# An eight-core attention and feed-forward kernel: weight splits of GpSimd and ScalarE placed elsewhere in their lists, and a fold cut in two

## The chip, the cores and the metric

The kernel runs on all 8 cores of one Trainium2 chip. Each core takes 4 of the 32 sequences (256 tokens, as two tiles of 128 tokens, called tile 0 and tile 1) through the whole model, with no exchange between cores. The metric is the device time of the slowest core in microseconds (us), as a median over runs. TensorE is called PE, and its weight loads PEld; VectorE is DVE, ScalarE is ACT, GpSimd is POOL, SyncE is SP.

## The reference

Four residual blocks, each on a normalised x of width 256:

```python
x = x + L0_xattn(layernorm(x), ctx, ...)   # 16 heads, 4 KV groups, rms-normed and rotated q and k, own keys causal
x = x + L0_ffn(layernorm(x), factors, bias)   # sum over 8 factor matrices / sqrt(8) + bias
x = x + L1_xattn(layernorm(x), ctx, seg, ...) # latent attention: kv_c = kv @ W_kvc, q_c = q @ W_dq, 16 heads, window of 8 keys
x = x + L1_ffn(layernorm(x), ...)             # below
```

The last block, from which the folded weights of this case come:

```python
attn = attention(rmsnorm(x, ln1_w), Wq, Wk, Wv, Wo)      # 16 heads of 16
mod  = 0.1 * tanh(attn @ A)                              # rank 16
h    = rmsnorm(x, ln2_w)
gate = silu(h @ W_in.T + mod * (h @ A) @ B)
out  = x + (gate * (h @ W_up.T)) @ W_down.T
```

Since attn is used only through attn @ A, the kernel folds Wv, Wo and A into one matrix `wu` before it is needed.

## The kernel before

Every engine has a list of calls written out by hand, in order, and waits on semaphores that count finished steps of the others. There is no scheduler: what stands behind a call in an engine's list waits until that call is done. PE's list ends last, and PE has work in almost every part of the span.

The layers follow each other. Attention 0 runs in units of one tile and one group of heads (units 0 to 7), attention 2 (the reference's L1_xattn) in units 8 to 11 of 8 heads, attention 3 (of the last block) in units 12 to 15, then the up, gate and down products. `transpose_x(layer, t)` makes the transposed input of a layer for tile t, which depends on the norm chain of that tile: `add_out` or `add_ffn` on DVE, `norm_stats` on DVE, `rstd_of(layer, t)` on POOL, `norm_x(layer, t)` on DVE (L916, writes `xn`), the transposes on PE (L1322), and the copy `x_high(layer, t)` on ACT (L536, writes `xT_f`).

The stretch around the change is the end of attention 0 for tile 1, and the start of attention 2 for tile 0:

- `queries2(i)` on PE makes queries for 4 heads of attention 2. ACT's `nope(i)` (L674) copies a part, DVE's `rope2(i)` (L1052 to L1054) rotates another, POOL's `rope_add2(i)` (L397) adds it, PE's `transpose_q2(i)` (L1479) transposes it into the bank `qT_ps`, and ACT's `queries2T(i)` (L682) copies that out. `scores2(w)` (L1491, L1495) needs the copies 2w and 2w+1.
- A softmax unit v then goes `max1(v)` on DVE (L985, L988), `exp1(v)` on ACT (L605), `invert1(v)` on DVE (L994, L996), `normalize(v)` on POOL (L373), `transpose_probs(v)` on PE (L1349), `probs_out(v)` on ACT (L611), `attend2` on PE (L1509).
- `fold_g` on PE and ACT makes `g_sb`, `spread_g` on DVE (L1071) spreads it into `gx`, and `fold_u` on PE (L1439) makes the values' weights in the bank `n_ps`. ACT's `fold_u_out` (L692) writes them to `wu`. First use of `wu` is `values3(0)` in attention 3.
- The weights of up and gate are split into a high and a low part: ACT's `gate_weights(k)` (L726, k = 0 to 3, 128x1024 each) makes the high part, POOL's `gate_weights(k)` (L416, k = 0 to 7, 128x512 each) the low part. The up products wait for four of POOL's eight, the gate products for all. Both are used after attention 2.
- POOL's `norm_weights(c)` (L408, L409) scales weights of attention 3. It waits for the transfer of `mod_w`, as `clear_b` (L402) ahead of it does. SP holds back the transfers of `wb` and of the down weights until `clear_b` has counted `wmul_done` to one.

PE's banks matter too: `transpose_x(1, 1)` writes half of `n_ps`, and must wait until what lay there before is read.

Of the kernel before, what the change touches and what calls it, by code (L numbers as in the profile page):

```python
# [21 lines left out]
P = 128  # L22
D = 256
CK = D // P
# [34 lines left out]
ACT = mybir.ActivationFunctionType  # L59
# [58 lines left out]
def program(nc, dram):  # L118
    with ExitStack() as ctx:
# [3 lines left out]
        s = {n: ctx.enter_context(nc.semaphore(n)) for n in SEMAPHORES}  # L123
# [22 lines left out]
        wv, gx = columns(mod_w, 3 * CK * D, [CK, D]), kv_arena("gx", 2048, [P, CK, HH, RA])  # L146
        wu = kv_arena("wu", 2560, [P, CK, D])
# [30 lines left out]
        ln12, quarter = small[:, 0:2 * CK].rearrange("p (k c) -> p k c", k=2), small[:, 2 * CK:]  # L178
# [149 lines left out]
        def _(pool):  # L328
# [12 lines left out]
            def rstd_of(layer, t):  # L341
                if layer == 0:
                    pool.wait_ge(s["halves_done"], 1)
                pool.wait_ge(of("var_done", t), layer + 1)
                pool.tensor_tensor(rstd[:, t:t + 1], var[:, t:t + 1], minus_half[:, 0:1], ALU.pow).then_inc(of("rstd_done", t), 1)
# [24 lines left out]
            def normalize(v, blocks):  # L370
                pool.wait_ge(s["inv_done"], v + 1)
                p = prob[:, v % 2].rearrange("p (b k) -> p b k", b=blocks)
                pool.tensor_tensor(p, p, along(s_inv[:, v % 2, 0:blocks], 2, 512 // blocks), ALU.mult).then_inc(s["pn_done"], 1)  # L373
# [8 lines left out]
            def add_bias(t):  # L382

                pool.wait_ge(of("xn_done", t), 2)
                pool.wait_ge(s["seg_in"], 32)
                pool.tensor_tensor(xres[:, t], xres[:, t], bias[:], ALU.add).then_inc(of("bias_done", t), 1)
# [5 lines left out]
            def rope_add2(i):  # L392
                heads = slice(4 * (i % 2), 4 * (i % 2) + 4)
                pool.wait_ge(s["rope2_done"], i + 1)
                if i >= 2:
                    pool.wait_ge(s["tr2_ready"], i - 1)
                pool.tensor_tensor(qf[:, heads, KC:], q2c[:, heads], q2s[:, heads], ALU.add).then_inc(s["add2_done"], 1)  # L397

            def clear_b():

                pool.wait_ge(s["mod_in"], 16)
                pool.memset(wb[:], 0.0).then_inc(s["wmul_done"], 1)  # L402

            def norm_weights(c):

                pool.wait_ge(s["mod_in"], 16)
                pool.wait_ge(s["late_in"], 3 * 16)
                pool.tensor_tensor(wa_s[:, c], wa[:, c], along(ln12[:, 1, c], 1, RA), ALU.mult)  # L408
                pool.tensor_tensor(wqk_s[:, :, c], wqk[:, :, c], along(along(ln12[:, 0, c], 1, 2), 2, D), ALU.mult  # L409
                                   ).then_inc(s["wmul_done"], 1)  # L410

            def gate_weights(k):

                row, cols = (k // 2 + CK) % (2 * CK), slice(k % 2 * FH, (k % 2 + 1) * FH)
                pool.wait_ge(s["wghi_done"], k // 2 + 1)
                pool.tensor_tensor(wg_lo[:, row, cols], wg_raw[:, row, cols], wg_hi[:, row, cols].bitcast(F32), ALU.subtract  # L416
                                   ).then_inc(s["wglo_done"], 1)
# [5 lines left out]
            def add_y(t):  # L423
                pool.wait_ge(of("xn_done", t), 4)
                pool.tensor_tensor(xres[:, t], xres[:, t], xn[:, t], ALU.add).then_inc(of("y_added", t), 1)
# [43 lines left out]
            normalize(7, 4)  # L469
            rstd_of(2, 0)  # L470
            clear_b()
            rope_add2(0)
            rope_add2(1)
            norm_weights(0)
            gate_weights(0)
            rope_add2(2)
            gate_weights(1)
            norm_weights(1)
            rstd_of(1, 1)
            rope_add2(3)  # L480
            gate_weights(2)
            add_bias(1)
            gate_weights(3)
            normalize(8, 8)
            rstd_of(2, 1)
            gate_weights(4)
            normalize(9, 8)
            gate_weights(5)
            rope_add2(4)
            rope_add2(5)  # L490
            rope_add2(6)
            gate_weights(6)
            rstd_of(3, 0)
            rrms_of(0)
            rope_add2(7)
            add_y(0)
            gate_weights(7)
            normalize(10, 8)
            normalize(11, 8)
            down_low(0)  # L500
            normalize(12, 8)
# [11 lines left out]
        def _(act):  # L513
# [150 lines left out]
            def compressed_high(t):  # L664
                act.wait_ge(of("qc_ready", t), 1)
                act.activation(qcT_hi[:, t], n_half(t)[0:QC, 0:P], ACT.Copy).then_inc(of("qchi_done", t), 1)

            def nope(i):

                b = i % 2  # L670
                act.wait_ge(s["q2_ready"], i + 1)
                if i >= 2:
                    act.wait_ge(s["tr2_ready"], i - 1)
                act.activation(qf[:, 4 * b:4 * b + 4, 0:KC], q_ps[b].rearrange("p (h n) -> p h n", n=P)[:, :, 0:KC], ACT.Copy  # L674
                               ).then_inc(s["nope_done"], 1)

            def queries2T(i):
                w, b = i // 2, i % 2
                act.wait_ge(s["tr2_ready"], i + 1)

                act.wait_ge(s["s_ready"], U1 + max(w - 1, 0))
                act.activation(q2T[:, w % 2, 4 * b:4 * b + 4].rearrange("p h t -> p (h t)"), qT_ps[:], ACT.Copy).then_inc(s["q2t_done"], 1)  # L682
# [3 lines left out]
                act.activation(g_sb[:], n_ps[:, 0:CK * RA].rearrange("p (c r) -> p c r", c=CK), ACT.Copy).then_inc(s["gfold_done"], 1)  # L686

            def fold_u_out():
                act.wait_ge(s["job_ready"], 11)
                act.wait_ge(s["late_in"], 3 * 16)  # L690
                for c in range(CK):
                    last = act.activation(wu[:, c], n_ps[:, c * D:(c + 1) * D], ACT.Copy, scale=ln12[:, 0, c:c + 1])  # L692
                last.then_inc(s["wu_done"], 1)

            def queries3(t):
# [27 lines left out]
            def gate_weights(k):  # L723
                row = (k + CK) % (2 * CK)
                act.wait_ge(s["wg_in"], 32)
                act.activation(wg_hi[:, row], wg_raw[:, row], ACT.Copy).then_inc(s["wghi_done"], 1)  # L726
# [97 lines left out]
            attention0_out(7)  # L824
            nope(2)
            queries2T(0)
            fold_u_out()
            queries2T(1)
            gate_weights(1)
            nope(3)  # L830
            queries2T(2)
            gate_weights(2)
            x_high(1, 1)
            exp1(8)
            queries2T(3)
            gate_weights(3)
            probs_out(8)
            exp1(9)
            x_high(2, 1)
            attention_out(8)  # L840
            compressed_high(1)
            nope(4)
            probs_out(9)
            nope(5)
# [412 lines left out]
        def _(pe):  # L1257
# [53 lines left out]
            def transpose_x(layer, t):  # L1311

                if layer == 0:
                    pe.wait_ge(s["ident_in"], 16)
                if layer == 1:
                    pe.wait_ge(s["wn_done"] if t == 0 else s["wu_done"], 4 if t == 0 else 1)
                if layer == 3:
                    pe.wait_ge(of("qclo_done", 1) if t == 0 else of("ha_done", 0), 1)
                pe.wait_ge(of("xn_done", t) if layer < 3 else of("yh_done", t), layer + 1 if layer < 3 else 1)
                src = xn if layer < 3 else yh  # L1320
                for c in range(CK):
                    last = pe.transpose(x_bank(layer, t)[:, c * P:(c + 1) * P], src[:, t, c * P:(c + 1) * P], ident[:])  # L1322
                last.then_inc(of("xT_ready", t), 1)
# [107 lines left out]
                        last = pe.matmul(n_ps[:, c * RA:(c + 1) * RA], wof[:, i, c * P:(c + 1) * P], wa[:, i], start=i == 0, stop=i == CK - 1)  # L1431
                last.then_inc(s["job_ready"], 1)

            def fold_u():
                pe.wait_ge(s["gx_done"], 1)

                for c in range(CK):
                    for i in range(CK):
                        last = pe.matmul(n_ps[:, c * D + i * P:c * D + (i + 1) * P], wv[:, i, c * P:(c + 1) * P],  # L1439
                                         gx[:, i].rearrange("p h r -> p (h r)"), start=True, stop=True)  # L1440
                last.then_inc(s["job_ready"], 1)

            def ffn0(t):
# [27 lines left out]
            def transpose_q2(i):  # L1471
                pe.wait_ge(s["nope_done"], i + 1)
                pe.wait_ge(s["add2_done"], i + 1)
                if i:
                    pe.wait_ge(s["q2t_done"], i)
                else:
                    pe.wait_ge(s["qt_done"], NC)
                for h in range(4):
                    last = pe.transpose(qT_ps[:, h * P:(h + 1) * P], qf[:, 4 * (i % 2) + h], ident[:])  # L1479
                last.then_inc(s["tr2_ready"], 1)  # L1480
# [248 lines left out]
            attend0(7)  # L1729
            queries2(2)  # L1730
            transpose_q2(0)
            fold_u()
            project_out0(7)
            transpose_q2(1)
            queries2(3)
# [3 lines left out]
            transpose_q2(3)  # L1739
            ffn0(1)  # L1740
            scores2(1)
            transpose_probs(8)
            attend2(0)
            transpose_x(2, 1)
            compress(1)
# [142 lines left out]
```

## Time and profile before

| | |
|---|---|
| median of 3 runs | 176.54 us (176.07 to 176.76) |
| time of the profiled execution | 176.11 us |
| its span, slowest core (core 7) | 174.1 us; all cores 172.7 to 174.1 |
| outside the span | 2.0 us |
| PE busy | 154.4 us (89% of the span) |
| PE weight loads busy | 114.4 us (66%) |
| DVE, ACT, POOL busy | 98.9, 97.6, 88.4 us (57%, 56%, 51%) |
| slices 35 and 36 of 40 | granted PE clock 0.7 and 0.8 of full speed, all others 0.9 or more |

The span runs from the first to the last instruction of the core. PE is the busiest engine; its times without work are short and lie between 85 and 120 us and near 153 us. In a timeline, one row merges instructions of a kind; the count of PE's rows (x8 for four matmuls in float32) is that of the hardware's passes. An idle time in square brackets names the engine and the operation that ended it. A row without brackets followed its predecessor at once.

### The profile page before, as it was taken

To read this page: it belongs to the slowest core of one execution; us is meant where nothing else is said; L and a number is where in the kernel's file an instruction comes from. 1 tells how busy PE (TensorE), PEld (TensorE's weight loads), DVE (VectorE), ACT (ScalarE), POOL (GpSimd) and SP (SyncE) were. 2 spreads that over 40 slices of the span, in tenths; PEclk is the share of its full clock that TensorE was granted. 3 is DMA by queue.
4 is the path that set the end of the run, shared out by engine and by line. 5 is a ranking of instruction groups with operands and counts; after the bars stand their busy time and mean duration, and the time that the engine had idled before them with its cause. 6 is when DMAs were issued, how large, how long until landed. Compare 5 with 4: busy or idle time off the path is not lost. (4 is left out here: it accounts for less than half of the span.)

```text
span 174.1 us, 3220 instructions; the slowest of 8 cores (172.7 to 174.1 us)
## 1 busy us (share of the span) xinstructions
PE 154.4 (89%) x1072; PEld 114.4 (66%) x1072; DVE 98.9 (57%) x224; ACT 97.6 (56%) x309; POOL 88.4 (51%) x96
## 2 busy tenths in 40 slices
PE   0495999889998999999899977998999989979993
PEld 0232444566786778998688655777777776666893
DVE  1534268895799465233435676359545723777670
ACT  2323767898686775586336565355764368253320
POOL 1244273659689667966309997368252830060000
PEclk9999999999999999999999999999999999978999
DMA  7799998099814203399580000000000000000000
GB/s 159 233 304 325 304 351 195 16 362 324 282 45 126 60 2 108 101 258 297 168 252 9 4 2 0 0 6 0 4 0 0 4 0 0 4 0 0 0 32 32
DMA packets 5615, 19.02 MB, mean 109 GB/s; under 512 B 1040, under 2 KB 1744, under 8 KB 4832
## 3 DMA queue, kind: packets, MB, share of 16 engines
q1 hardware_dynamic: 5456, 18.76, 35.7%
q8 instruction: 9, 0.15, 0.3%
q10 hardware_dynamic: 144, 0.07, 0.1%
q14 instruction: 6, 0.05, 0.1%
HBM read 18.56 MB, written 0.26 MB: 108 GB/s over the span
## 5 line engine op out<-in xcount | busy, mean ns | idle before, releaser
L373 POOL TENSOR_TENSOR prob<-prob,s_inv 128x512 f32<-128x512 f32 x16 | 17.0, 1065 | 23.5 <-DVE s_inv L996 19.6
L352 POOL TENSOR_TENSOR rs<-ms,minus_half 128x4 f32<-128x4 f32 x12 | 13.4, 1117 | 11.9 <-DVE ms L939 11.7
L562 ACT ACTIVATE sq<-q_ps 128x128 f32<-128x128 f32 x48 | 12.6, 281 | 6.8 <-PE q_ps L1267 3.3
L611 ACT ACTIVATE probT<-t_ps 128x512 f32<-128x512 f32 x16 | 9.5, 596 | 12.2 <-PE t_ps L1349 12.1
L1375 PE MATMUL out_ps<-wo,att 128*128 128x256 f32 x64 | 15.2, 381 | 0.0
L360 POOL TENSOR_TENSOR qr<-qc,qs 128x512 f32<-128x512 f32 x10 | 12.7, 1266 | 4.8 <-DVE qs L963 4.8
L1375 PEld LDWEIGHTS out_ps<-wo,att 128*128 128x128 f32 x64 | 11.5, 190 | 1.6 <-issue 0.4
L598 ACT ACTIVATE prob<-s_ps,s_bias 128x128 f32<-128x128 f32 x32 | 11.3, 376 | 1.2 <-DVE s_bias L971 1.1
L397 POOL TENSOR_TENSOR qf<-qc,qs 128x256 f32<-128x256 f32 x8 | 6.0, 752 | 10.8 <-DVE qs L1054 10.8
L952 DVE TENSOR_TENSOR qn<-q_ps,rs 128x512 f32<-128x512 f32 x12 | 8.2, 687 | 5.7 <-POOL rs L352 4.7
L1349 PE MATMUL t_ps<-ident,prob 128*128 128x128 f32 x64 | 9.9, 277 | 1.6 <-POOL prob L373 1.6
L562 ACT ACTIVATION_READ_ACCUMULATOR sq<-q_ps 128x1 f32 x48 | 10.2, 212 | 0.0
L416 POOL TENSOR_TENSOR wg_lo<-wg_raw,wg_hi 128x512 fp32r<-128x512 f32 x8 | 10.2, 1269 | 0.0
L961 DVE TENSOR_TENSOR qc<-qn,cos_w 128x512 f32<-128x512 f32 x10 | 9.3, 934 | 1.2 <-POOL qr L360 0.9
L1277 PE MATMUL q_ps<-wq,xT_f 128*128 128x512 f32 x20 | 9.5, 598 | 0.2 <-DVE qn L952 0.2
L1349 PEld LDWEIGHTS t_ps<-ident,prob 128*128 128x128 f32 x64 | 7.4, 140 | 3.3 <-POOL prob L373 1.9
L380 POOL TENSOR_TENSOR fsum<-fsum,fac 128x512 f32<-128x512 f32 x7 | 9.1, 1295 | 0.0
L605 ACT ACTIVATE prob<-sq 128x512 f32<-128x512 f32 x8 | 5.0, 631 | 7.0 <-DVE sq L988 6.9
L1336 PEld LDWEIGHTS s_ps<-keysT,qT 128*128 128x128 f32 x64 | 8.1, 191 | 0.7 <-issue 0.5
L1336 PE MATMUL s_ps<-keysT,qT 128*128 128x128 f32 x64 | 8.5, 276 | 0.0
L1361 PE MATMUL o_ps<-probT,vals 128*128 128x256 f32 x32 | 8.4, 385 | 0.0
L994 DVE TENSOR_REDUCE s_sum<-prob 128x8 f32<-128x512 f32 x8 | 5.5, 685 | 5.0 <-ACT prob L605 5.0
(230 smaller groups left out, 411.1 us busy)
## 6 DMA issues: line engine op xcount, KB each, us to landing
mla_v<-in_mla_v SPq DMA_DIRECT2D x1, 2560.0 KB, 14.0
wq<-in_wq SPq DMA_DIRECT2D x4, 512.0 KB, 13.4
wo<-in_wo SPq DMA_DIRECT2D x4, 512.0 KB, 17.0
fac<-in_factors SPq DMA_DIRECT2D x7, 256.0 KB, 2.6
mla_q<-in_mla_q SPq DMA_DIRECT2D x1, 1280.0 KB, 5.4
mod_w<-in_mod_w SPq DMA_DIRECT2D x1, 1024.0 KB, 8.5
wg_raw<-in_w_upT SPq DMA_DIRECT2D x1, 1024.0 KB, 10.8
wg_raw<-in_w_inT SPq DMA_DIRECT2D x1, 1024.0 KB, 13.0
```

Of the source, the lines that this page charges most:

```text
L352: pool.tensor_tensor(rs[:, j % 2], ms[:, j % 2], minus_half[:, 0:G], ALU.pow).then_inc(s["rs_done"], 1)
L360: pool.tensor_tensor(qr[:, n % 2], qc[:], qs[:], ALU.add).then_inc(s["radd_done"], 1)
L373: pool.tensor_tensor(p, p, along(s_inv[:, v % 2, 0:blocks], 2, 512 // blocks), ALU.mult).then_inc(s["pn_done"], 1)
L416: pool.tensor_tensor(wg_lo[:, row, cols], wg_raw[:, row, cols], wg_hi[:, row, cols].bitcast(F32), ALU.subtract).then_inc(s["wglo_done"], 1)
L562: last = act.activation(sq[:, g], q_ps[j % 2][:, g * HD:(g + 1) * HD], ACT.Square, accum_out=ss[:, j % 2, g:g + 1])
L598: last = act.activation(prob[:, b, k * P:(k + 1) * P], s_ps[:, k * P:(k + 1) * P], ACT.Exp, bias=s_bias[:, b, k:k + 1], accum_out=s_sum[:, ...
L611: act.activation(probT[:, v % 2], t_ps[:], ACT.Copy).then_inc(s["pt_done"], 1)
L961: dve.tensor_tensor(qc[:], qn[:, j % 2], along(cos_w[:, k], 1, G), ALU.mult)
L1277: last = pe.matmul(q_ps[j % 2], xT_f[:, c, t], wks[:, c] if kind == "s" else wq[:, g, c], start=c == 0, stop=c == CK - 1)
L1336: pe.matmul(s_ps[:, k * P:(k + 1) * P], qT[:, b, q, 2 * h:2 * h + 2].rearrange("p h t -> p (h t)"), keysT[:, SPT * t + q, g], start=k == 0 ...
L1349: last = pe.transpose(t_ps[:, k * P:(k + 1) * P], prob[:, v % 2, k * P:(k + 1) * P], ident[:])
L1375: last = pe.matmul(out_ps[:, t * D:(t + 1) * D], att0[:, u % 2, h], wo[:, g * HPG + h], start=g == 0 and h == 0, stop=g == G - 1 and h == ...
```

## The change

The change touches the lists of POOL, ACT and PE, and `fold_u`:

- POOL: both `norm_weights` move from behind the first `rope_add2` calls to the place right behind `clear_b`. The low parts 0 to 7 of the gate and up weights are placed anew: 3, 6 and 7 stand later than before, and `add_bias(1)` stands ahead of 2.
- ACT: `fold_u_out`, and the high parts 1, 2 and 3, stand later. `nope(3)` now stands ahead of the high part 1, `x_high(1, 1)`, `exp1(8)` and `queries2T(3)` ahead of the high part 2.
- PE: `fold_u` is now two calls of one half each, behind `scores2(1)` and behind `transpose_probs(8)`. They write the bank `qT_ps` and wait for `queries2T(3)`. `transpose_q2(4)`, the next to write that bank, waits for `wu_done`. `transpose_x(1, 1)` no longer waits for `wu_done` but for `gfold_done`.

```diff
--- before.py
+++ after.py
@@ -469,33 +469,33 @@
             normalize(7, 4)
             rstd_of(2, 0)
             clear_b()
+            norm_weights(0)
+            norm_weights(1)
             rope_add2(0)
             rope_add2(1)
-            norm_weights(0)
             gate_weights(0)
+            gate_weights(1)
             rope_add2(2)
-            gate_weights(1)
-            norm_weights(1)
             rstd_of(1, 1)
             rope_add2(3)
+            add_bias(1)
             gate_weights(2)
-            add_bias(1)
-            gate_weights(3)
             normalize(8, 8)
             rstd_of(2, 1)
+            gate_weights(3)
+            normalize(9, 8)
             gate_weights(4)
-            normalize(9, 8)
             gate_weights(5)
             rope_add2(4)
             rope_add2(5)
             rope_add2(6)
-            gate_weights(6)
             rstd_of(3, 0)
             rrms_of(0)
             rope_add2(7)
             add_y(0)
+            gate_weights(6)
+            normalize(10, 8)
             gate_weights(7)
-            normalize(10, 8)
             normalize(11, 8)
             down_low(0)
             normalize(12, 8)
@@ -686,10 +686,10 @@
                 act.activation(g_sb[:], n_ps[:, 0:CK * RA].rearrange("p (c r) -> p c r", c=CK), ACT.Copy).then_inc(s["gfold_done"], 1)
 
             def fold_u_out():
-                act.wait_ge(s["job_ready"], 11)
+                act.wait_ge(s["job_ready"], 12)
                 act.wait_ge(s["late_in"], 3 * 16)
                 for c in range(CK):
-                    last = act.activation(wu[:, c], n_ps[:, c * D:(c + 1) * D], ACT.Copy, scale=ln12[:, 0, c:c + 1])
+                    last = act.activation(wu[:, c], qT_ps[:, c * D:(c + 1) * D], ACT.Copy, scale=ln12[:, 0, c:c + 1])
                 last.then_inc(s["wu_done"], 1)
 
             def queries3(t):
@@ -824,21 +824,21 @@
             attention0_out(7)
             nope(2)
             queries2T(0)
-            fold_u_out()
             queries2T(1)
+            nope(3)
             gate_weights(1)
-            nope(3)
             queries2T(2)
-            gate_weights(2)
             x_high(1, 1)
             exp1(8)
             queries2T(3)
-            gate_weights(3)
+            gate_weights(2)
             probs_out(8)
             exp1(9)
             x_high(2, 1)
             attention_out(8)
             compressed_high(1)
+            fold_u_out()
+            gate_weights(3)
             nope(4)
             probs_out(9)
             nope(5)
@@ -1313,7 +1313,7 @@
                 if layer == 0:
                     pe.wait_ge(s["ident_in"], 16)
                 if layer == 1:
-                    pe.wait_ge(s["wn_done"] if t == 0 else s["wu_done"], 4 if t == 0 else 1)
+                    pe.wait_ge(s["wn_done"] if t == 0 else s["gfold_done"], 4 if t == 0 else 1)
                 if layer == 3:
                     pe.wait_ge(of("qclo_done", 1) if t == 0 else of("ha_done", 0), 1)
                 pe.wait_ge(of("xn_done", t) if layer < 3 else of("yh_done", t), layer + 1 if layer < 3 else 1)
@@ -1431,13 +1431,12 @@
                         last = pe.matmul(n_ps[:, c * RA:(c + 1) * RA], wof[:, i, c * P:(c + 1) * P], wa[:, i], start=i == 0, stop=i == CK - 1)
                 last.then_inc(s["job_ready"], 1)
 
-            def fold_u():
+            def fold_u(c):
                 pe.wait_ge(s["gx_done"], 1)
-
-                for c in range(CK):
-                    for i in range(CK):
-                        last = pe.matmul(n_ps[:, c * D + i * P:c * D + (i + 1) * P], wv[:, i, c * P:(c + 1) * P],
-                                         gx[:, i].rearrange("p h r -> p (h r)"), start=True, stop=True)
+                pe.wait_ge(s["q2t_done"], 4)
+                for i in range(CK):
+                    last = pe.matmul(qT_ps[:, c * D + i * P:c * D + (i + 1) * P], wv[:, i, c * P:(c + 1) * P],
+                                     gx[:, i].rearrange("p h r -> p (h r)"), start=True, stop=True)
                 last.then_inc(s["job_ready"], 1)
 
             def ffn0(t):
@@ -1471,6 +1470,8 @@
             def transpose_q2(i):
                 pe.wait_ge(s["nope_done"], i + 1)
                 pe.wait_ge(s["add2_done"], i + 1)
+                if i == 4:
+                    pe.wait_ge(s["wu_done"], 1)
                 if i:
                     pe.wait_ge(s["q2t_done"], i)
                 else:
@@ -1729,7 +1730,6 @@
             attend0(7)
             queries2(2)
             transpose_q2(0)
-            fold_u()
             project_out0(7)
             transpose_q2(1)
             queries2(3)
@@ -1739,7 +1739,9 @@
             transpose_q2(3)
             ffn0(1)
             scores2(1)
+            fold_u(0)
             transpose_probs(8)
+            fold_u(1)
             attend2(0)
             transpose_x(2, 1)
             compress(1)
```

POOL from `clear_b` on, before; L402 is `clear_b`, L397 `rope_add2`, L408 and L409 `norm_weights`, L416 `gate_weights`, L345 `rstd_of`:

```order
L402 MEMSET wb 128x1024
L397 TENSOR_TENSOR qf<-qc,qs 128x4x64 x2
L408 TENSOR_TENSOR wa_s<-late 128x16
L409 TENSOR_TENSOR wqk_s<-mod_w,late 128x2x256
L416 TENSOR_TENSOR wg_lo<-wg_raw,wg_hi 128x512
L397 TENSOR_TENSOR qf<-qc,qs 128x4x64
L416 TENSOR_TENSOR wg_lo<-wg_raw,wg_hi 128x512
L408 TENSOR_TENSOR wa_s<-late 128x16
L409 TENSOR_TENSOR wqk_s<-mod_w,late 128x2x256
L345 TENSOR_TENSOR rstd<-var,minus_half 128x1
```

And after:

```order
L402 MEMSET wb 128x1024
L408 TENSOR_TENSOR wa_s<-late 128x16
L409 TENSOR_TENSOR wqk_s<-mod_w,late 128x2x256
L408 TENSOR_TENSOR wa_s<-late 128x16
L409 TENSOR_TENSOR wqk_s<-mod_w,late 128x2x256
L397 TENSOR_TENSOR qf<-qc,qs 128x4x64 x2
L416 TENSOR_TENSOR wg_lo<-wg_raw,wg_hi 128x512 x2
L397 TENSOR_TENSOR qf<-qc,qs 128x4x64
L345 TENSOR_TENSOR rstd<-var,minus_half 128x1
L397 TENSOR_TENSOR qf<-qc,qs 128x4x64
```

In the second list, L408 and L409 stand twice ahead of the first L397, and nothing of `norm_weights` is left ahead of the L345 of tile 1.

ACT from `queries2T(0)` (L682) to `queries2T(3)` (the last row), before; L692 is `fold_u_out`, L726 `gate_weights`, L674 `nope(3)`:

```order
L682 ACTIVATE q2T<-qT_ps 128x512
L692 ACTIVATE wu<-n_ps,late 128x256 x2
L682 ACTIVATE q2T<-qT_ps 128x512
L726 ACTIVATE wg_hi<-wg_raw 128x1024
L674 ACTIVATE qf<-q_ps 128x4x64
L682 ACTIVATE q2T<-qT_ps 128x512
L726 ACTIVATE wg_hi<-wg_raw 128x1024
L536 ACTIVATE xT_f<-n_ps 128x2x128
L605 ACTIVATE prob<-sq 128x512
L682 ACTIVATE q2T<-qT_ps 128x512
```

And after:

```order
L682 ACTIVATE q2T<-qT_ps 128x512 x2
L674 ACTIVATE qf<-q_ps 128x4x64
L726 ACTIVATE wg_hi<-wg_raw 128x1024
L682 ACTIVATE q2T<-qT_ps 128x512
L536 ACTIVATE xT_f<-n_ps 128x2x128
L605 ACTIVATE prob<-sq 128x512
L682 ACTIVATE q2T<-qT_ps 128x512
L726 ACTIVATE wg_hi<-wg_raw 128x1024
```

L692 is gone from this stretch, and of the two rows L726 ahead of L536 (`x_high(1, 1)`) one is left, now behind L674.

PE from `ffn0(1)` to `transpose_x(2, 1)`, after; L1438 is half of `fold_u`, L1492 and L1496 `scores2(1)`, L1349 `transpose_probs(8)`, L1510 `attend2(0)`:

```order
L1446 MATMUL n_ps<-fsum,xT_f 128x256 x2
L1492 MATMUL s_ps<-seg_mask,ident_b 128x512
L1496 MATMUL s_ps<-keysT,q2T 64x64 x16
L1438 MATMUL qT_ps<-gx,mod_w 128x128 x2
L1349 MATMUL t_ps<-ident,prob 128x128 x4
L1438 MATMUL qT_ps<-gx,mod_w 128x128 x2
L1510 MATMUL o_ps<-probT,vdiag 128x256 x2
L1322 MATMUL n_ps<-ident,xn 128x128 x2
```

The same stretch before, with that file's line numbers, had no such row:

```order
L1447 MATMUL n_ps<-fsum,xT_f 128x256 x2
L1491 MATMUL s_ps<-seg_mask,ident_b 128x512
L1495 MATMUL s_ps<-keysT,q2T 64x64 x16
L1349 MATMUL t_ps<-ident,prob 128x128 x4
L1509 MATMUL o_ps<-probT,vdiag 128x256 x2
L1322 MATMUL n_ps<-ident,xn 128x128 x2
```

Two rows are new in it, one on either side of L1349; the four-fold row of L1439 that stood between the first two `transpose_q2` calls is gone.

## Rows read from the trace of the kernel before

**Rows 1.** First line of the page: span of the slowest core, and of all.
```profile
span 174.1 us, 3220 instructions; the slowest of 8 cores (172.7 to 174.1 us)
```

**Rows 2.** All cores: span, and mean granted TensorE clock.
```profile
core 7: 174.1 us, clock 0.990
```

**Rows 3.** Timeline, PE, 93 to 106: start, duration, engine, line, operation, idle before.
```profile
93.30 1.06 PE L1439 MATMUL n_ps<-gx,mod_w 128*128 128x128 f32 x8
94.19 1.89 PE L1375 MATMUL out_ps<-wo,att 128*128 128x256 f32 x8
...
97.21 0.39 PE L1491 MATMUL s_ps<-seg_mask,ident_b 128*128 128x512 bf16 x1
...
98.61 0.66 PE L1479 MATMUL qT_ps<-ident,qf 128*128 128x128 f32 x4
99.69 0.41 PE L1322 MATMUL n_ps<-ident,xn 128*128 128x128 f32 x2 [0.43 <-DVE xn L916]
...
101.17 1.13 PE L1447 MATMUL n_ps<-fsum,xT_f 128*128 128x256 f32 x4 [0.32 <-ACT xT_f L536]
102.18 0.39 PE L1491 MATMUL s_ps<-seg_mask,ident_b 128*128 128x512 bf16 x1
...
104.34 0.66 PE L1349 MATMUL t_ps<-ident,prob 128*128 128x128 f32 x4 [0.69 <-POOL prob L373]
105.69 1.13 PE L1509 MATMUL o_ps<-probT,vdiag 128*128 128x256 f32 x4 [0.69 <-ACT probT L611]
```

**Rows 4.** Timeline, ScalarE, 94 to 111.
```profile
94.39 0.84 ACT L692 ACTIVATE wu<-n_ps,late 128x256 f32<-128x256 f32 x2
...
99.80 1.05 ACT L726 ACTIVATE wg_hi<-wg_raw 128x1024 fp32r<-128x1024 f32 x1
...
101.01 0.63 ACT L605 ACTIVATE prob<-sq 128x512 f32<-128x512 f32 x1
101.53 0.60 ACT L682 ACTIVATE q2T<-qT_ps 128x512 f32<-128x512 f32 x1
...
110.72 0.38 ACT L674 ACTIVATE qf<-q_ps 128x256 f32<-128x256 f32 x1 [2.22 <-PE q_ps L115]
```

**Rows 5.** Timeline, VectorE, 84 to 103.
```profile
84.63 1.01 DVE L916 TENSOR_SCALAR xn<-xres,mv,rstd 128x256 f32<-128x256 f32 x1 [0.67 <-POOL rstd L345]
...
92.05 0.92 DVE L1071 TENSOR_TENSOR gx<-g_sb,late 128x256 f32<-128x256 f32 x1 [0.18 <-ACT g_sb L686]
...
98.40 0.42 DVE L1052 TENSOR_TENSOR qc<-q_ps,late 128x256 f32<-128x256 f32 x1 [0.99 <-ACT qf L674]
...
99.14 0.40 DVE L916 TENSOR_SCALAR xn<-xres,mv,rstd 128x256 f32<-128x256 f32 x1
...
100.18 0.69 DVE L988 TENSOR_TENSOR sq<-s_ps,s_max 128x512 f32<-128x512 f32 x1
...
102.39 0.20 DVE L996 RECIPROCAL s_inv<-s_sum 128x8 f32<-128x8 f32 x1
```

**Rows 6.** Timeline, GpSimd, 84 to 105.
```profile
84.54 0.95 POOL L402 MEMSET wb<- 128x1024 f32 x1
91.22 1.46 POOL L397 TENSOR_TENSOR qf<-qc,qs 128x256 f32<-128x256 f32 x2 [5.73 <-DVE qs L1054]
92.64 0.40 POOL L408 TENSOR_TENSOR wa_s<-late 128x16 f32<-128x16 f32 x1
...
97.17 0.20 POOL L408 TENSOR_TENSOR wa_s<-late 128x16 f32<-128x16 f32 x1
97.34 1.03 POOL L409 TENSOR_TENSOR wqk_s<-mod_w,late 128x512 f32<-128x512 f32 x1
98.34 0.54 POOL L345 TENSOR_TENSOR rstd<-var,minus_half 128x1 f32<-128x1 f32 x1
...
102.01 1.27 POOL L416 TENSOR_TENSOR wg_lo<-wg_raw,wg_hi 128x512 fp32r<-128x512 f32 x1
103.25 1.03 POOL L373 TENSOR_TENSOR prob<-prob,s_inv 128x512 f32<-128x512 f32 x1
```

## The prediction

> **What bounds the kernel now.** I read the page first, then all cores, then the timeline of each engine between 84 and 120 us, since the change touches only that stretch. The page gives a span of 174.1 us on core 7, with cores between 172.7 and 174.1 [rows 1]. In the timeline PE follows one instruction with the next nearly everywhere; what it waits for in this stretch is small, and always tile 1's: 0.43 us for `xn` of layer 1, 0.32 for its copy on ACT, 0.69 for the first probabilities of attention 2, 0.69 for their copy [rows 3]. The reader should also see what isn't a wait: the `fold_u` row, from 93.30 to the next row's start at 94.19, is 0.89 us of PE work in front of `project_out0(7)`, on which tile 1's norm chain hangs [rows 3]. So the end of the span is set by PE's list, and this stretch is limited by PE work that isn't urgent, and by work on ACT and POOL that stands in front of the chain.
>
> **PE up to scores2(0).** `project_out0(7)` waits for ACT's copy of unit 7, which had come before the fold began, so it starts at 93.30 in place of 94.19. `transpose_q2(1)`, `queries2(3)` and `scores2(0)` follow in PE's order. `scores2(0)` moves from 97.21 to 96.32 [rows 3]. Its other input, `queries2T(1)`, no longer has `fold_u_out` (0.84 us, rows 4) ahead of it on ACT. Step: -0.89 us.
>
> **The layer 1 norm of tile 1.** `rope2(3)` on DVE waits for `nope(3)` on ACT, which waited behind the high part 1. PE starts `scores2(0)` as `queries2(3)` is finished, so `nope(3)` can now start at about 96.40. It takes 0.38 us as its like at 110.72 does [rows 4], and DVE starts 0.05 later: 96.83 in place of 98.40. `xn` follows 0.74 later as before (99.14 less 98.40, rows 5): 97.57, 1.57 earlier. `rstd` must be there by then. It stood right behind `norm_weights(1)` (1.03 us, ending as `rstd` began at 98.34), and now follows the variance, which DVE makes ahead of `rope2(3)`; it takes 0.54 [rows 6], less than the 0.74 of the rotation. PE's transposes come 0.55 after `xn` starts (99.69 less 99.14): 98.12. PE by its own list would be there at 97.72 plus 0.38, the same. Step: -1.57 us, and the wait of 0.43 is gone.
>
> **transpose_q2(3) and ffn0(1).** The former needs the copy `queries2T(2)`: the transposes at 97.72 take 0.66 [rows 3], the copy 0.60 [rows 4], so with the hand-offs it starts at 99.1, and not right behind the `xn` transposes. `x_high(1, 1)` no longer stands behind the high part 2 (1.05 us at 99.80, rows 4), so `ffn0(1)` follows 0.38 behind, at 99.5, and its next instruction could start 1.01 later (102.18 less 101.17), at 100.5.
>
> **scores2(1).** Its other path: `xn` starts at 97.57, DVE's subtraction 1.04 later (100.18 less 99.14) and takes 0.69, ending at 99.30 [rows 5]; `exp1(8)` starts at 99.37 in place of 101.01; `queries2T(3)` 0.52 later, and PE 0.65 after that [rows 3, 4]: 100.54. Both paths agree. Step: 102.18 to 100.54, -1.64.
>
> **The probabilities of unit 8.** From the start of `exp1(8)` to the end of the reciprocal is 1.58 us (102.59 less 101.01), so 100.95 now. POOL took the product only at 103.25, behind a low part of 1.27 that began at 102.01 [rows 6]. Now the rest of its list there (`rope_add2(3)`, `add_bias(1)`, low part 2) ends at about 100.5: the first at 98.5, then 0.73 for the second (half of the pair's 1.46, which has the same tile size) and 1.27. The product runs 1.03 from 101.0 to 102.0. PE is later: `scores2(1)` takes 1.40 to its successor (98.61 less 97.21), so 101.94, then half the fold, 0.45, so `transpose_probs(8)` starts at 102.39 against 104.34. Step: -1.95. The half fold costs 0.3 of path; the other 0.14 lies in what was a wait.
>
> **The second half of the fold** stands where PE waits for the copy of the probabilities: 1.35 us lie between `transpose_probs(8)` and `attend2(0)` (105.69 less 104.34), of which the transposes use 0.38 and the half 0.45. It is free; without that cover it would cost 0.45.
>
> **Behind it** PE's list is unchanged and close to full, so the 1.95 should stay. What was moved there must fit. ACT: `fold_u_out` (0.84) and high part 3 (1.05) stand ahead of `nope(4)`. ACT was idle for 2.22 us there [rows 4], so 1.89 fits with 0.33 over. `transpose_q2(4)` waits for `wu_done`, but stands behind `attend2(1)` in PE's list, and that behind a copy which ACT makes after `nope(4)`. POOL: low parts 3, 6 and 7 stand in or next to waits for DVE, and are used only after attention 2; `rope_add2(2)` now stands behind two low parts rather than one and a `norm_weights`, which gives 92.7 + 2.54 = 95.2, as before. SP's transfers hang on `clear_b`, which hasn't moved. All at nothing.
>
> **norm_weights.** Their four instructions (0.20 and 1.03, twice; rows 6) go into an idle time of 5.73 us before 91.22 [rows 6]. One thing stands against it. `xn` of layer 2, tile 0, at 84.63 took 1.01 in place of the 0.40 at 99.14: it ended just behind POOL's memset of 84.54 to 85.49 [rows 5, 6]. DVE was held by POOL's instruction, and now POOL has four more right behind. PE's next transposes hang on this `xn`. Who goes first when one POOL instruction ends and the next is ready? At 92.68 the second `rope_add2` ended, DVE's `gx` (92.05, 0.92 long) had been held and ended at 92.97, and POOL's `wa_s` at 92.64 took 0.40, where the other one, at 97.17, took 0.20: DVE went first [rows 5, 6]. So I take 0 for it; the bounds are 0 and 2.46 (all four).
>
> The Trainium skill (SBUF — State Buffer, Who interferes with whom) says that a VectorE instruction which uses both of its ports and a GpSimd instruction shut each other out for a whole instruction, whichever starts first. The 1.01 us row agrees. By that alone `xn` would be held again at each new GpSimd instruction that got in first, which is the first rival below; by the row of `gx` it isn't, and the sum stays.
>
> **Sum.** 0.89 + 0.68 + 0.07 + 0.31 = 1.95 us. The profiled execution had 176.11 us, which gives 174.16. It stands 0.43 below the median of the runs, from which the same sum gives 174.59; I forecast 174.4. Bounds of the unknown parts: the fold in two halves in another bank could cost between nothing (gain 2.24) and its whole 0.89 on the path (gain 1.35); ACT's margin of 0.33 could turn into a lateness of as much.
>
> **Rivals.**
>
> *The port goes to POOL.* Place: `xn` at 84.63. It would be held until all four are done, 2.46 us, and the layer 2 input of tile 0 with it, where PE has little else. 176.11 - 1.95 + 2.46 = 176.6; if that wait also lets PE's clock fall, as on core 7 (below), 1.4 more, 178.0: slower. It decides as soon as the hold exceeds 1.95. For it: the 1.01 row. Against: the `gx` and `wa_s` rows. Chance 0.08.
>
> *The chain is gained only in part.* PE gets its 0.89 but tile 1's chain is held by a third thing that the fold or the waits hid, say the copy in front of `transpose_q2(3)`, or ACT's two moved operations in front of `nope(4)`. Then the gain is 0.9 to 1.3: 175.0. For it: ACT's margin is 0.33 us, and that of `rstd` 0.2. Against it: each path worked out above ends within 0.4 us of PE's own, so one of them would have to be late by 0.6. Chance 0.20.
>
> *The clock.* Core 7 has a mean granted clock of 0.990 and the longest span, 1.4 us above the shortest [rows 1, 2]. The slowest core counts. If no core falls, 174.16 - 1.4 = 172.8. Nothing in the change speaks for it, but 1.95 us of shift moves the place. Chance 0.12.
>
> *No effect*, as all of it is given back by a wait in attention 3: 176.1. Against it: PE is nearly full there. Chance 0.05. The forecast keeps 0.55, with 173.7 to 174.8.
>
> **Numbers.** A change of under 0.5% (0.88 us) can't be told from none here, so faster means below 175.66. The forecast, the clock and most of the partial gain are: 0.82. Within 0.5%: no effect, the rest of the partial gain and the milder half of the port, 0.12. Slower, the port with the clock, and what I haven't seen: 0.06. The range goes from the clock's 173.0 to beyond the partial gain, 175.8.
>
> **What would show it.** In the timeline after: `project_out0(7)` right behind `transpose_q2(0)`; `xn` of layer 1, tile 1, at 97.6; `scores2(1)` at 100.5; the two half folds of 0.45, the second with ACT's copy still running; `transpose_probs(8)` at 102.4; `nope(4)` with some 0.3 us of idle time before it; `xn` at 84.63 still 1.0 long. The prediction is wrong if that `xn` is over 2 us, if PE has a new wait between 106 and 120 us, or if the shift at 120 us isn't that at the end of the span.

## The result, and the profile after

The changed kernel takes 175.1 us as a median of 6 runs (173.66 to 193.24), the kernel before 176.46 us as a median of its 6 runs (176.02 to 178.68). The ratio of the two is 0.9896, with a 95% interval of 0.9863 to 0.9929; it leaves out the runs in the chip's slower state (178.68 before, 193.24 and 176.66 after), which the medians include. On 176.46 us that is 1.84 us less (1.25 to 2.42), so the change made the kernel faster by about 1%. The forecast was 1.95 us less, at 174.4 us with a range of 173.0 to 175.8.

The profiled execution took 174.56 us, 1.55 less than the profiled one of before. Its page begins with the span; the second line is each engine's busy time, the last the granted PE clock in 40 slices, in tenths (its one low digit is the 36th; in the kernel before the 36th and 37th were low):

```profile
span 172.5 us, 3223 instructions; the slowest of 8 cores (170.2 to 172.5 us)
...
PE 154.3 (89%) x1072; PEld 115.0 (67%) x1072; DVE 98.6 (57%) x224; ACT 97.6 (57%) x309; POOL 88.5 (51%) x96
...
PEclk9999999999999999999999999999999999969999
```

PE is as busy as before (154.3 us against 154.4): the change took no matmul from it. The span is 1.6 us shorter than that of [rows 1]. Five of the eight cores, with span and mean granted clock:

```profile
core 0: 172.3 us, clock 0.990
...
core 3: 172.1 us, clock 0.990
core 4: 170.2 us, clock 1.000
...
core 6: 170.6 us, clock 1.000
core 7: 172.5 us, clock 0.990
```

The slowest core is again core 7, and again with a clock of 0.990 [rows 2]. Cores 4 and 6, whose clock didn't fall, are 2.3 and 1.9 us ahead of it.

### The stretch of the change, on PE

The timeline of PE on core 7 of the changed kernel: start, duration, line, operation, and in brackets the idle time before it with what ended it. L1480 is `transpose_q2`, L1438 a half of the fold:

```profile
86.01 0.44 PE L1322 MATMUL n_ps<-ident,xn 128*128 128x128 f32 x2
...
93.62 1.89 PE L1375 MATMUL out_ps<-wo,att 128*128 128x256 f32 x8
...
96.64 0.39 PE L1492 MATMUL s_ps<-seg_mask,ident_b 128*128 128x512 bf16 x1
...
98.05 0.66 PE L1480 MATMUL qT_ps<-ident,qf 128*128 128x128 f32 x4
98.54 0.38 PE L1322 MATMUL n_ps<-ident,xn 128*128 128x128 f32 x2
99.48 0.63 PE L1480 MATMUL qT_ps<-ident,qf 128*128 128x128 f32 x4 [0.56 <-ACT q2T L682]
99.94 1.03 PE L1446 MATMUL n_ps<-fsum,xT_f 128*128 128x256 f32 x4
100.81 0.38 PE L1492 MATMUL s_ps<-seg_mask,ident_b 128*128 128x512 bf16 x1
...
102.20 0.71 PE L1438 MATMUL qT_ps<-gx,mod_w 128*128 128x128 f32 x4
102.75 0.60 PE L1349 MATMUL t_ps<-ident,prob 128*128 128x128 f32 x4
103.19 0.61 PE L1438 MATMUL qT_ps<-gx,mod_w 128*128 128x128 f32 x4
104.04 1.13 PE L1510 MATMUL o_ps<-probT,vdiag 128*128 128x256 f32 x4 [0.24 <-ACT probT L611]
105.00 0.38 PE L1322 MATMUL n_ps<-ident,xn 128*128 128x128 f32 x2
...
117.97 0.41 PE L1322 MATMUL n_ps<-ident,cT 128*128 128x128 f32 x2 [0.56 <-DVE cT L1066]
```

First read the first row. The transposes of tile 0's layer 2 input come before everything that was changed in PE's list. They began at 86.01, against 85.69 in the profiled execution of before: 0.32 us later. POOL's `clear_b`, which stands ahead of the first call that was moved on any engine, is later by the same 0.32 (84.86 after 84.54), so the reason lies in front of the change. On this core it lies far in front: PE's row that waits for the transfer of the weights `wvc` starts at 15.28 after 14.96, also 0.32 later. On core 6 the transposes began 0.13 earlier (below). A comparison of the two traces has to take this offset out, or else 0.3 us of the effect is lost. With 0.32 subtracted:

| step | predicted | read | less 0.32 | before |
|---|---|---|---|---|
| `project_out0(7)` | 93.30 | 93.62 | 93.30 | 94.19 |
| `scores2(0)` | 96.32 | 96.64 | 96.32 | 97.21 |
| `xn`, layer 1, tile 1 (DVE) | 97.57 | 97.84 | 97.52 | 99.14 |
| its transposes | 98.12 | 98.54 | 98.22 | 99.69 |
| `transpose_q2(3)` | 99.1 | 99.48 | 99.16 | 100.23 |
| `ffn0(1)` | 99.5 | 99.94 | 99.62 | 101.17 |
| `scores2(1)` | 100.54 | 100.81 | 100.49 | 102.18 |
| product of unit 8 (POOL) | 101.0 | 101.28 | 100.96 | 103.25 |
| `transpose_probs(8)` | 102.39 | 102.75 | 102.43 | 104.34 |
| `attend2(0)` | 103.74 | 104.04 | 103.72 | 105.69 |

The column before is that of [rows 3, 5, 6], and for `transpose_q2(3)` the row of L1479 at 100.23 in the same trace. At `attend2(0)` the shift is 105.69 less 103.72, or 1.97 us. The waits of [rows 3], 0.43, 0.32, 0.69 and 0.69, sum to 2.13. In their place stand 0.56 and 0.24 in the list above: 0.80. So 1.33 us of the shift is wait that PE no longer has. The windows give nearly the same in another way. Each row below is a stretch of core 7, from 86 us to just before `transpose_x(2, 1)`: its bounds, its length, then the busy time of PE, PEld, DVE, ACT and POOL with the number of instructions, the granted clock, and DMA. First the kernel before:

```profile
86.00:106.65 20.65, 17.77 (x150) 14.14 (x149) 12.00 (x31) 11.77 (x23) 14.38 (x17) 1.00 0.22 62
```

And the changed kernel:

```profile
86.00:105.00 19.00, 17.56 (x151) 14.43 (x151) 11.60 (x31) 10.40 (x20) 13.10 (x16) 1.00 0.23 67
```

PE was busy for 17.77 of 20.65 us, and is now for 17.56 of 19.00. Its idle time went from 2.88 to 1.44. The first window starts 0.31 us behind the first transposes and the second with them; from 85.69 the kernel before has 18.08 busy of 20.96, and the same 2.88 idle. So 1.44 of the 1.97 us was idle time, and 0.53 was counted as busy, although both stretches have 151 matmul instructions. Part of that is seen at a wait: the row of `transpose_q2(2)` took its full 0.66 us ahead of the wait for `xn`, and now its successor starts 0.49 behind it. The fold itself got no cheaper: it took 0.89 us to the start of the next row, and the first half alone now takes 0.55. It now lies partly where PE had nothing else.

### Does the shift last?

On core 7, `transpose_x(3, 0)` is at 117.97 after 119.63, and the last matmul of the kernel starts at 169.52 (below) after 171.11: 1.66 and 1.59 us earlier, or 1.98 and 1.91 with the offset taken out. Core 6 is a cleaner witness, since its clock stayed at 1.000 in both. The first and the last row of the same stretch on core 6, before:

```profile
85.54 0.44 PE L1322 MATMUL n_ps<-ident,xn 128*128 128x128 f32 x2
...
106.51 0.38 PE L1322 MATMUL n_ps<-ident,xn 128*128 128x128 f32 x2
```

And after:

```profile
85.41 0.44 PE L1322 MATMUL n_ps<-ident,xn 128*128 128x128 f32 x2
...
104.40 0.38 PE L1322 MATMUL n_ps<-ident,xn 128*128 128x128 f32 x2
```

From the first transposes to the second it takes 20.97 us before and 18.99 after: 1.98 less, as on core 7 (20.96 and 18.99). Its last matmul starts at 167.68, after 169.79: 2.11 earlier, of which 0.13 is the earlier start. Its span is 170.6 us after 172.7. The other six cores agree: on each of the eight, the stretch between the two transposes takes 20.96 to 20.98 us before, and 18.99 or 19.00 after. What differs from core to core is the start: the first transposes moved by anything from 0.58 us earlier (core 4) to 0.56 later (core 0).

Between 106 and 120 us PE has no wait that it didn't have before; on core 7 the two of 0.47 and 0.56 are in both traces. So on core 6 nothing of the 1.98 us is given back between 105 us and the end. That was the forecast's assumption for what stands behind the change.

### The profile page after: what moved, and what is told of

The parts are those of the page before. It is cut to its first block and busy times, and to the rows that moved or that the text cites. A ratio compares the mean times of both kernels' runs of the same rounds, so it can differ in the third digit from the quotient of the medians.

```text
span 172.5 us, 3223 instructions; the slowest of 8 cores (170.2 to 172.5 us)
## 1 busy us (share of the span) xinstructions
PE 154.3 (89%) x1072; PEld 115.0 (67%) x1072; DVE 98.6 (57%) x224; ACT 97.6 (57%) x309; POOL 88.5 (51%) x96
## 5 line engine op out<-in xcount | busy, mean ns | idle before, releaser
L1349 PE MATMUL t_ps<-ident,prob 128*128 128x128 f32 x64 | 10.3, 285 | 0.9 <-POOL prob L373 0.9
L416 POOL TENSOR_TENSOR wg_lo<-wg_raw,wg_hi 128x512 fp32r<-128x512 f32 x8 | 10.3, 1295 | 0.0
L397 POOL TENSOR_TENSOR qf<-qc,qs 128x256 f32<-128x256 f32 x8 | 6.0, 752 | 7.4 <-DVE qs L1054 7.3
L1349 PEld LDWEIGHTS t_ps<-ident,prob 128*128 128x128 f32 x64 | 7.7, 144 | 2.5 <-POOL prob L373 1.0
```

The lines of the kernel that those rows point to most:

```text
L1349: last = pe.transpose(t_ps[:, k * P:(k + 1) * P], prob[:, v % 2, k * P:(k + 1) * P], ident[:])
```

## The experiments

No further kernel was run. What follows rests on the two traces and on the comparison of cores within them. What would need a kernel with one part of the change alone is named as open below.

The cores of one execution do serve as one comparison. All eight run the same program, and two of them differ in whether the granted clock fell. PE on core 7, in the changed kernel, from the transposes of unit 14's probabilities on (L1349), and then its last matmul:

```profile
152.13 1.07 PE L1349 MATMUL t_ps<-ident,prob 128*128 128x128 f32 x4 [0.91 <-POOL prob L373]
...
153.86 0.63 PE L113 MATMUL n_ps<-wg_hi,xT_lo 128*128 128x512 f32 x1
...
169.52 0.28 PE L115 MATMUL o_ps<-wd_hi,act_hi 128*128 128x256 f32 x1
```

And core 6 in the same execution:

```profile
151.56 0.66 PE L1349 MATMUL t_ps<-ident,prob 128*128 128x128 f32 x4 [0.91 <-POOL prob L373]
...
152.52 0.39 PE L113 MATMUL n_ps<-wg_hi,xT_lo 128*128 128x512 f32 x1
...
167.68 0.28 PE L115 MATMUL o_ps<-wd_hi,act_hi 128*128 128x256 f32 x1
```

Both cores stood idle for 0.91 us in front of L1349. On core 7 the four transposes then took 1.07 us and the 512-column product 0.63, on core 6 0.66 and 0.39. The page's 36th slice shows a granted clock of 0.6 there, so for part of the slice it was at the lower of its two levels, 1.2 GHz instead of 2.4. From L1349 to the last matmul, core 7 needs 17.39 us and core 6 16.12: the fall cost 1.27 us. In the kernel before the same two cores need 17.30 and 16.14 (153.81 to 171.11, and 153.65 to 169.79), a cost of 1.16. So the time of the slowest core contains some 1.2 us of clock in both kernels, and the change neither removed nor made it. Since core 6 had the same wait and kept its clock, the wait alone does not decide it.

## Why the prediction was right, point by point

**PE up to scores2(0)**, forecast 0.89 us earlier: read 0.89. `project_out0(7)` follows `transpose_q2(0)` without a gap, so ScalarE's copy of unit 7 was indeed there.

**The layer 1 norm of tile 1**, forecast 1.57 us earlier at `xn` and at its transposes: read 1.62 and 1.47. The rows of ACT on core 7 (the first is `nope(3)`, then `x_high(1, 1)` and `exp1(8)`; the last three are the fold's copy, high part 3 and `nope(4)`):

```profile
96.69 0.38 ACT L674 ACTIVATE qf<-q_ps 128x256 f32<-128x256 f32 x1
...
99.23 0.38 ACT L536 ACTIVATE xT_f<-n_ps 128x256 f32<-128x256 f32 x1
99.61 0.63 ACT L605 ACTIVATE prob<-sq 128x512 f32<-128x512 f32 x1
...
106.75 0.82 ACT L692 ACTIVATE wu<-qT_ps,late 128x256 f32<-128x256 f32 x2
107.46 1.06 ACT L726 ACTIVATE wg_hi<-wg_raw 128x1024 fp32r<-128x1024 f32 x1
109.08 0.38 ACT L674 ACTIVATE qf<-q_ps 128x256 f32<-128x256 f32 x1 [0.56 <-PE q_ps L115]
```

And of DVE (`xn` of layer 2 tile 0, `gx`, the first instruction of `rope2(3)`, `xn` of layer 1 tile 1, the reciprocal of unit 8):

```profile
84.95 1.01 DVE L916 TENSOR_SCALAR xn<-xres,mv,rstd 128x256 f32<-128x256 f32 x1 [0.67 <-POOL rstd L345]
...
92.38 0.91 DVE L1071 TENSOR_TENSOR gx<-g_sb,late 128x256 f32<-128x256 f32 x1 [0.18 <-ACT g_sb L686]
...
97.11 0.43 DVE L1052 TENSOR_TENSOR qc<-q_ps,late 128x256 f32<-128x256 f32 x1 [0.26 <-ACT qf L674]
...
97.84 0.40 DVE L916 TENSOR_SCALAR xn<-xres,mv,rstd 128x256 f32<-128x256 f32 x1
...
101.00 0.20 DVE L996 RECIPROCAL s_inv<-s_sum 128x8 f32<-128x8 f32 x1
```

`nope(3)` starts at 96.69, 96.37 with the offset, where 96.40 was predicted, and `rope2(3)` and `xn` follow as before. `xn` waits for nothing of POOL: in POOL's rows below, `rstd` (L345) ends at 97.47, before `rope2(3)` does. The 0.10 us that the transposes lost against the prediction lies in PE's own pace: `transpose_q2(2)` at 98.05 was followed 0.49 us later, not 0.38. I had taken the 0.38 from transposes that nothing interrupted. It is small, and `scores2(1)` did not hang on it.

**transpose_q2(3), ffn0(1), scores2(1)**: 99.1, 99.5, 100.54 predicted, 99.16, 99.62, 100.49 read. The prediction said that `transpose_q2(3)` would have to wait for ACT's copy. It does, 0.56 us: a wait that was not in the list before. It costs next to nothing: the transposes end at 100.11, and ACT's copy of them starts at 100.15, 0.54 us behind the start of `exp1(8)`, where it was 0.52 before. So the path through PE and the path through `exp1(8)` now arrive together, and whoever looks for more here has to shorten both.

**The probabilities of unit 8**, forecast 1.95 us earlier, read 1.91. POOL's rows on core 7, with `clear_b`, the four instructions of `norm_weights`, the pair of `rope_add2`, `rstd` of layer 1 tile 1, and the product of unit 8:

```profile
84.86 0.95 POOL L402 MEMSET wb<- 128x1024 f32 x1
85.77 0.25 POOL L408 TENSOR_TENSOR wa_s<-late 128x16 f32<-128x16 f32 x1
85.99 1.03 POOL L409 TENSOR_TENSOR wqk_s<-mod_w,late 128x512 f32<-128x512 f32 x1
86.99 0.21 POOL L408 TENSOR_TENSOR wa_s<-late 128x16 f32<-128x16 f32 x1
87.16 1.03 POOL L409 TENSOR_TENSOR wqk_s<-mod_w,late 128x512 f32<-128x512 f32 x1
91.55 1.45 POOL L397 TENSOR_TENSOR qf<-qc,qs 128x256 f32<-128x256 f32 x2 [3.36 <-DVE qs L1054]
...
96.92 0.55 POOL L345 TENSOR_TENSOR rstd<-var,minus_half 128x1 f32<-128x1 f32 x1 [0.59 <-DVE var L912]
...
101.28 1.04 POOL L373 TENSOR_TENSOR prob<-prob,s_inv 128x512 f32<-128x512 f32 x1 [0.53 <-DVE s_inv L996]
```

The product now starts 0.53 us after POOL ran out of work; before it came at once behind a low part. It ends at 102.32, and `transpose_probs(8)` starts at 102.75. With the 0.06 us between POOL's end and PE's start in [rows 3, 6], PE could have begun at 102.38, so the first half of the fold costs 0.37 us of path here (0.3 predicted). The term that was mis-sized is the half itself: from its start to the next row's it takes 0.55 us, not 0.45, and the second one, 103.19 on, ran with ACT's copy and left 0.24 us of wait in front of `attend2(0)`. The second half is thus free, as said, with less cover left than the 0.5 us that the prediction's numbers gave.

Term by term the sum is less exact than its total. Up to `scores2(0)`, the transposes of `xn`, `scores2(1)`, `transpose_probs(8)` and `attend2(0)` it had 0.89, 0.68, 0.07, 0.31 and 0; the table gives 0.89, 0.58, 0.22, 0.22 and 0.06. The deviations of up to 0.15 us cancel, so the agreement of 1.95 with 1.97 is in part luck. The start of each single step is within 0.12 us of its forecast.

**Behind it.** ACT's idle time in front of `nope(4)` is 0.56 us where 0.33 was worked out. The sum of 0.84 and 1.05 took no account of the overlap of successive rows: from 106.75 to the end of the high part, 108.52, is 1.77, and its start lies 0.09 ahead of the end of the row before it. POOL's `rope_add2(2)` and the later low parts gave PE no new wait up to 120 us.

**norm_weights and the port.** `xn` of layer 2 tile 0 takes 1.01 us as before. It starts at 84.95, is held while the memset runs (84.86 to 85.81), and ends at 85.96. POOL's next instruction, ready at once now, is on record from 85.77 and took 0.25 us, against 0.21 for its twin at 86.99, which fits that DVE went first. All eight cores show the same 1.01 and 0.25. The first rival, that POOL would keep the port for all four, is refuted for this place: the bound of 2.46 us is read as 0. The rule of the Trainium skill (SBUF — State Buffer, Who interferes with whom), by which the second comer is held for the whole instruction, agrees with the 1.01 us. The row shows in addition that one further instruction in the same queue did not extend the hold. Whether the hold of 0.6 us is on the path is not decided by this: PE's transposes at 86.01 follow `attend0(6)` without an idle time, but they also start 0.05 us behind the end of `xn`, as they did before.

**The other rivals.** "Gained only in part" fell: the median of 175.1 us is just what it named (175.0), but the shift is 1.97 us, and no third thing held the chain. "No effect" fell: 1.98 us is still there at the end on core 6. "The clock" didn't come about: cores 0 and 7 had a mean clock of 0.990 in both profiled executions, and core 3 in the changed one as well. Its price of 1.4 us was also too high: it is the whole difference of two spans, of which the clock makes 1.16. In the fastest run, of 173.66 us, the slowest core had a span of 171.7 us, and a clock of 0.990 as well. So the clock doesn't explain the 0.8 us between that run and the profiled one; that run has no trace.

**The size of the total.** The profiled execution gave 1.55 us less than its forerunner where the sum says 1.95. The difference is in two terms that the sum didn't have: 0.32 us of later start on core 7, and 0.09 more from L1349 at 152.13 to the last matmul (17.39 us against 17.30), where the clock fell. Taken from the 1.97 us read at `attend2(0)` they leave 1.56. The change doesn't touch what sets the start.

## What stays open

Four things would need kernels that weren't run.

- How much each part is worth alone. The rows suggest that the fold's move without the new orders would gain almost nothing: `xn` would still wait behind `norm_weights(1)`, whose end at 98.34 hangs on POOL's own list, and most of the 0.89 us would turn into waits. The new orders without the fold's move would gain about 1.4, as an estimate: the product of unit 8, with the offset out, would end 0.89 later than now, at 102.89, and `transpose_probs(8)` start 0.06 behind it, at 102.95 instead of 104.34. If so, the two are worth more together than apart. No run shows it.
- Whether the split of the fold matters. Both halves in front of `transpose_probs(8)` should cost about 0.45 to 0.55 us of the gain, as an estimate from half of the fold's 0.89 and from the 0.55 of the first half:

```diff
             fold_u(0)
-            transpose_probs(8)
             fold_u(1)
+            transpose_probs(8)
```

- Whether `xn`'s 0.6 us of hold by the memset is on the path: GpSimd could wait for it before `clear_b`.
- What makes the clock fall on some cores behind the 0.91 us wait near 152 us, and whether a few spare matmuls there would keep it. That is 1.2 us of the slowest core, in both kernels.

## What to carry to other kernels

Look for work with a late deadline that stands in front of a norm or softmax chain on any engine, not only the busiest. Here PE's busy time over the span didn't change, and 1.4 us of its idle time went when the fold, ACT's high parts and POOL's `norm_weights` no longer stood ahead of the chain. Large pieces without urgency can be cut to the size of the waits of the engine that runs them: the second half of the fold took up 0.45 us of a wait of 0.69 for a copy, while the first half, placed where the wait was already nearly gone, cost 0.37. And when two traces are compared for an effect of 1%, find the last instruction that both share ahead of the change and take out the offset there; it was a sixth of the effect on core 7, and had the opposite sign on core 6.

## What the runs showed of the hardware

A VectorE instruction held by a GpSimd instruction ended 0.15 us after that one did, although GpSimd had four more right behind (84.95 to 85.96, against the memset's end at 85.81). And in one execution the granted clock fell on core 7 and not on core 6, behind the same wait of 0.91 us; that cost core 7 1.16 us before and 1.27 after.
